# Loads issued step by step from ScalarE, chunk 2 ahead at two mixtures, and the output in four pieces

### What is the reference?

```python
x = x + 0.5 * ffn(layernorm(x))       # F, two layers of the code below
x = x + ssm(layernorm(x))             # S
x = x + 0.5 * ffn(layernorm(x))       # F
x = x + 0.5 * moe(layernorm(x))       # M
x = x + unit(layernorm(x))            # U
x = x + 0.5 * moe(layernorm(x))       # M

# a layer of ffn
q, k, v = split(shift_token(x) @ wqkv)
q, k = l2norm(q) * qs, l2norm(k) * ksc
q = q * cos * scale + rotate_half(q) * sin * scale
k = k * cos / scale + rotate_half(k) * sin / scale
x = x + local_attention(q, k, v) @ wo
h = layernorm(shift_token(x)) @ w1 + b1
x = x + (a * gelu(g)) @ w2 + b2       # a, g are the halves of h

# moe
probs = softmax(xf @ w_router)
topk_w, topk_idx = top_k(probs, 2)    # of 8 experts
out = sum over the two experts of topk_w * (gelu(xf @ w1[e] + b1[e]) @ w2[e] + b2[e])

# unit (the kernel keeps only what reaches the output)
u, v = silu(rms_norm(x) @ u_w.T + u_b), silu(rms_norm(x) @ v_w.T + v_b)
x = (u * v * t_zero) @ o_w.T + o_b + x
```

### Which lines change?

Loads: SyncE loads only the first two chunks of tokens, the first chunk's rotary tables (in four pieces, behind the first tokens), the mask and the router. All others are issued by ScalarE at the end of its steps 0 to 14 of the first F block. The semaphore of a chunk's tables counts four pieces. Order: rank(0, 0), rank(0, 2) and in the unit rank(1, 1) stand earlier in the lists; the unit takes the third chunk's output and tokens ahead of the fourth's. GpSimd copies the rows of all four tiles for the first of the two experts before those for the second, and each half waits for its own copy of the rows. Output: one transfer for each chunk, once that chunk is updated.

```diff
         @block.sync
-            for c in range(NCH):
+            def load_tokens(c):
                 sp.dma_start(X[:, c * C:(c + 1) * C], ins["x"][:, c * C:(c + 1) * C]).then_inc(x_in[c], 16)
-            sp.wait_ge(x_in[1], 16)
-            sp.dma_start(ROT[:, :, 0:C], ins["rot"][:, :, 0:C]).then_inc(rot_in[0], 16)
+
+            load_tokens(0)
+            sp.wait_ge(x_in[0], 16)
+            for k in range(4):
+                sp.dma_start(ROT[:, k, 0:C], ins["rot"][:, k, 0:C]).then_inc(rot_in[0], 16)
+            load_tokens(1)
             sp.dma_start(OT[:, 0:3].rearrange("p h n -> p (h n)"), ins["mask"]).then_inc(mask_in, 16)
-            sp.dma_start(ROT[:, :, C:2 * C], ins["rot"][:, :, C:2 * C]).then_inc(rot_in[1], 16)
-            sp.dma_start(WM[0], ins["wm"][0]).then_inc(wm_in[0], 16)
-            sp.dma_start(SSMP[:, 0:SSM_COLS], ins["ssm"][:, 0:SSM_COLS]).then_inc(ssm_in, 16)
-            for c in range(2, NCH):
-                sp.dma_start(ROT[:, :, c * C:(c + 1) * C], ins["rot"][:, :, c * C:(c + 1) * C]).then_inc(rot_in[c], 16)
-            sp.dma_start(WA[1], ins["wa"][1]).then_inc(wa_in[1], 16)
-            sp.dma_start(WM[1], ins["wm"][1]).then_inc(wm_in[1], 16)
             sp.dma_start(WR, ins["mwr"]).then_inc(wrc, 16)
...
-            x_whole(sp, len(plan))
-            sp.dma_start(out, X).then_inc(x_out, 16)
-            sp.wait_ge(x_out, 16)
+            for c in range(NCH):
+                sp.wait_ge(x_moe, NCH + c + 1)
+                sp.dma_start(out[:, c * C:(c + 1) * C], X[:, c * C:(c + 1) * C]).then_inc(x_out, 16)
+            sp.wait_ge(x_out, 16 * NCH)
...
         TensorE, end of ffn
                 hidden(6, s, 0)
+                if run:
+                    rank(0, 0)
                 pe.wait_ge(copied, 2 * n)
...
                 transpose_out(31, n - 1, s, 0)
-                if run:
-                    rank(0, 0)
                 output(7, s)
...
         TensorE, unit
                 enter(1)
-                up(2, range(3))
+                up(2, range(2))
                 rank(1, 1)
-                up(2, range(3, 4))
-                up(3)
+                up(2, range(2, 4))
+                up(3, range(2))
                 down(2)
+                up(3, range(2, 4))
+                enter(2)
                 down(3)
-                enter(2)
                 rank(1, 2)
...
         ScalarE, in each step of ffn
+                    if run == 0:
+                        later_loads(s)
...
+            def later_loads(s):
+                def tokens(c):
+                    act.dma_start(X[:, c * C:(c + 1) * C], ins["x"][:, c * C:(c + 1) * C]).then_inc(x_in[c], 16)
+                def table(c, k):
+                    act.dma_start(ROT[:, k, c * C:(c + 1) * C], ins["rot"][:, k, c * C:(c + 1) * C]).then_inc(rot_in[c], 16)
+                if s == 0:
+                    table(1, 0)
+                    table(1, 2)
+                if s == 1:
+                    table(1, 1)
+                    table(1, 3)
+                if s in (2, 3):
+                    tokens(s)
+                if s == 3:
+                    act.dma_start(SSMP[:, 0:SSM_COLS], ins["ssm"][:, 0:SSM_COLS]).then_inc(ssm_in, 16)
+                if s == 4:
+                    act.dma_start(WM[0], ins["wm"][0]).then_inc(wm_in[0], 16)
+                if 4 <= s < 12:
+                    table(s // 4 + 1, (0, 2, 1, 3)[s % 4])
+                if s == 12:
+                    act.dma_start(WA[1], ins["wa"][1]).then_inc(wa_in[1], 16)
+                if s == 14:
+                    act.dma_start(WM[1], ins["wm"][1]).then_inc(wm_in[1], 16)
...
         VectorE, end of ffn and mixture
                 divide(n - 1)
-                gate(6, gg - 2, 0)
                 if run:
                     rank(0, 0)
+                gate(6, gg - 2, 0)
                 residual(7, gg - 1)
...
                     pick(0, 2)
                     moments(0, 2)
+                    rank(0, 2)
                 else:
                     ssm_normed(1, 0)
                 mlp_residual(7, gg - 1)
...
                 if moe == 0:
-                    rank(0, 2)
                     pick(0, 3)
...
         VectorE, unit
                 pick(1, 1)
+                rank(1, 1)
                 scaled(3)
-                rank(1, 1)
                 gates(2)
+                added(2)
                 gates(3)
-                added(2)
-                added(3)
                 pick(1, 2)
                 moments(1, 2)
                 rank(1, 2)
+                added(3)
                 pick(1, 3)
...
         GpSimd, mixture
-                    pool.wait_ge(xtok_done, 2 * k + 2)
                     pool.wait_ge(rank_dve, RANK_STEPS * (k + 1))
-                    for t in range(c * TILES, (c + 1) * TILES):
-                        for j in range(2):
+                    for j in range(2):
+                        pool.wait_ge(xtok_done, 2 * k + 1 + j)
+                        for t in range(c * TILES, (c + 1) * TILES):
                             nc.gpsimd.indirect_dma_start(
```

More of the change, by code:

```diff
@@ L350, in ssm_norm @@
             return SN_ORDER.index((c, p)) + 1
-        def x_whole(eng, k):
-            if k == 0:
-                for c in range(NCH):
[L356 to L366, removed]
         def after(eng, s, n):
@@ L411, in _ @@
         def _(sp):
-            for c in range(NCH):
+            def load_tokens(c):
                 sp.dma_start(X[:, c * C:(c + 1) * C], ins["x"][:, c * C:(c + 1) * C]).then_inc(x_in[c], 16)
-            sp.wait_ge(x_in[1], 16)
-            sp.dma_start(ROT[:, :, 0:C], ins["rot"][:, :, 0:C]).then_inc(rot_in[0], 16)
-            sp.dma_start(OT[:, 0:3].rearrange("p h n -> p (h n)"), ins["mask"]).then_inc(mask_in, 16)
-            sp.dma_start(ROT[:, :, C:2 * C], ins["rot"][:, :, C:2 * C]).then_inc(rot_in[1], 16)
-            sp.dma_start(WM[0], ins["wm"][0]).then_inc(wm_in[0], 16)
-            sp.dma_start(SSMP[:, 0:SSM_COLS], ins["ssm"][:, 0:SSM_COLS]).then_inc(ssm_in, 16)
-            for c in range(2, NCH):
-                sp.dma_start(ROT[:, :, c * C:(c + 1) * C], ins["rot"][:, :, c * C:(c + 1) * C]).then_inc(rot_in[c], 16)
-            sp.dma_start(WA[1], ins["wa"][1]).then_inc(wa_in[1], 16)
-            sp.dma_start(WM[1], ins["wm"][1]).then_inc(wm_in[1], 16)
+            load_tokens(0)
[3 more added lines that the diff above has]
+            load_tokens(1)
+            sp.dma_start(OT[:, 0:3].rearrange("p h n -> p (h n)"), ins["mask"]).then_inc(mask_in, 16)
             sp.dma_start(WR, ins["mwr"]).then_inc(wrc, 16)
@@ L1647, in rotate @@
                     if run == 0 and s < HP * NCH and s % HP == 0:
-                        dve.wait_ge(rot_in[c], 16)
+                        dve.wait_ge(rot_in[c], 64)
                     after(dve, rot_sum, n)
@@ L2035, in cosine @@
                 if n < HP * NCH and n % HP == 0:
-                    pool.wait_ge(rot_in[c], 16)
+                    pool.wait_ge(rot_in[c], 64)
                 pool.wait_ge(copied, 2 * n + 2)
```

### What did one profiled run look like?

The page is one execution under the profiler, slowest core; times in us unless marked ns, Lnnn a source line. Parts: engine busy times, 40 slices in busy tenths (PEclk is TensorE's granted clock), DMA queues, the critical chain, the costliest instruction groups (busy, mean ns, idle before and its releaser), DMA issues.

```text
span 1160.4 us, 26015 instructions
## 1 busy us (share of the span) xinstructions
PE 995.0 (86%) x9072; PEld 628.4 (54%) x9072; DVE 720.3 (62%) x1657; ACT 682.5 (59%) x1311; POOL 513.6 (44%) x392
## 2 busy tenths in 40 slices
PE   4699999999998877789999999998919977836995
PEld 1355555555555356355555555555419974526985
DVE  0578677778776544477777767768674432674441
ACT  2576686686684562566676676574516654724661
POOL 2455456556432524455454454352554540363441
PEclk9799999999999977899999999999959997867997
DMA  9544444454434600444443444343422222021223
GB/s 354 122 115 112 95 91 110 97 125 111 104 82 103 73 1 3 92 111 113 109 111 90 95 111 94 91 111 75 177 64 62 66 81 58 21 62 51 66 63 121
DMA packets 89087, 109.99 MB, mean 95 GB/s; under 512 B 20128, under 2 KB 74144, under 8 KB 88064
## 3 DMA queue, kind: packets, MB, share of 16 engines
q1 hardware_dynamic: 84128, 97.35, 35.0%
q0 software_dynamic: 4544, 9.35, 2.3%
q10 hardware_dynamic: 288, 1.63, 0.3%
HBM read 62.66 MB, written 12.07 MB: 64 GB/s over the span
## 4 chain that ended last, share of the span: by engine, by line
PE 64%; ACT 15%; issue 7%; DVE 5%; DMA 4%; POOL 3%; SPq 1%; DVEq 0%; ACTq 0%; POOLq 0%
PE banks L607 7%; PE banks L954 6%; PE banks L964 6%; PE banks L680 5%; PE banks L694 5%; PE banks L638 3%; PE banks L769 3%; PE banks L687 3%; PE banks L655 3%; POOL moe_rows L2022 2%; PE banks L744 2%; PE banks L739 2%; PE banks L663 2%; ACT arena L1201 2%; ACT arena L1206 2%
## 5 line engine op out<-in xcount | busy, mean ns | idle before, releaser
L2050 POOL TENSOR_TENSOR arena<-arena 128x1024 f32<-128x1024 f32 x64 | 150.9, 2358 | 325.1 <-DVE arena L1650 322.2
L2039 POOL TENSOR_TENSOR arena<-arena 128x1024 f32<-128x1024 f32 x64 | 151.0, 2359 | 41.7 <-ACT arena L1201 41.7
L1642 DVE TENSOR_REDUCE arena<-banks 128x4 f32<-128x512 f32 x128 | 82.4, 686 | 95.3 <-PE banks L638 95.2
L1193 ACT ACTIVATE arena<-banks,arena 128x512 f32<-128x512 f32 x128 | 80.6, 680 | 91.8 <-PE banks L687 91.4
L607 PE MATMUL banks<-arena 128*128 128x512 f32 x256 | 128.6, 627 | 6.7 <-DVE arena L1542 5.9
L2029 POOL DMA_INDIRECT moe_outs<-arena x78 | 80.8, 1036 | 99.1 <-DVE arena L1892 91.0
L1385 ACT ACTIVATE arena<-banks,arena 128x128 f32<-128x128 f32 x312 | 89.3, 370 | 57.1 <-PE banks L954 56.8
L2022 POOL DMA_INDIRECT moe_rows<-arena x64 | 62.9, 983 | 97.3 <-DVE arena L1623 75.6
L1650 DVE TENSOR_TENSOR arena<-arena 128x1024 f32<-128x1024 f32 x64 | 78.1, 1220 | 27.7 <-DMA arena<-arena 27.7
L1206 ACT ACTIVATE arena<-banks 128x1024 f32<-128x1024 f32 x64 | 65.6, 1025 | 46.0 <-PE banks L607 45.1
L964 PE MATMUL banks<-arena 128*128 x624 | 86.3, 281 | 4.3 <-ACT arena L1385 4.1
(11 more groups left out here) (220 smaller groups left out, 1913.7 us busy)
## 6 DMA issues: line engine op xcount, KB each, us to landing
arena<-arena SPq DMA_DIRECT2D x256, 128.0 KB, 3.8
arena<-rstd SPq DMA_DIRECT2D x128, 256.0 KB, 4.3
arena<-moe_rows SPq DMA_DIRECT2D x78, 64.5 KB
arena<-in_rot SPq DMA_DIRECT2D x4, 1024.0 KB, 11.3
arena<-in_mw SPq DMA_DIRECT2D x2, 2048.0 KB, 11.7
arena<-moe_outs SPq DMA_DIRECT2D x16, 256.0 KB, 4.6
arena<-ssm_a SPq DMA_DIRECT2D x4, 512.0 KB, 6.5
arena<-ssm_kernel SPq DMA_DIRECT2D x2, 1024.0 KB, 12.1
```

Source lines behind the costliest of these rows:

```text
L2039: nc.gpsimd.tensor_tensor(TA[:, n % 2], RAW, ROTV[:, :, 0, c * C:(c + 1) * C], ALU.mult).then_inc(cos_done, 1)
L2050: nc.gpsimd.tensor_tensor(TA[:, n % 2], TA[:, n % 2], TB, ALU.add).then_inc(rot_sum, 1)
```

### How long did it take before?

| | before |
|---|---|
| median of 3 runs, lowest to highest | 1160.94 us, 1160.2 to 1164.77 |
| the profiled execution: its own time, its span | 1162.35 us, 1160.4 us |
| TensorE (PE) busy | 995.0 us, 86% |
| VectorE (DVE), ScalarE (ACT), GpSimd (POOL) busy | 720.3 us, 682.5 us, 513.6 us |
| window 22 to 34 us: PE busy, granted clock | 3.21 of 12.00 us, 0.64 |
| window 34 to 60 us: PE, ACT busy, granted clock | 21.14, 15.89 of 26.00 us, 0.86 |
| window 60 to 90 us: PE, ACT busy | 27.41, 22.31 of 30.00 us |
| window 120 to 150 us: PE, ACT busy | 29.71, 19.85 of 30.00 us |
| row copies L2022 on POOL | x64, mean 983 ns, from 819.5 to 1047.2 us |
| POOL idle before L2022 | 97.3 us, of it 75.6 us ended by DVE L1623 |
| transfers landed in the first 60 us | 13.91 MB |

### What did the forecast say?

The prediction took the chain of waits as the bound, with TensorE nearly saturated from 90 us on. 7.2 - 2.5 + 2.1 + 2 + 1 = 9.8 us off 1160.94 gave 1151.1 us; it predicted 1150.5 us, range 1144.5 to 1156.5.

### Did it help?

Run time stayed within half a per cent, down by 0.47%.

| | before | after |
|---|---|---|
| median of ten runs, lowest to highest | 1160.57 us, 1157.99 to 1166.84 | 1155.08 us, 1153.13 to 1161.44 |
| ratio of the times, 95% interval | | 0.9953, 0.9933 to 0.9972 |
| span of the profiled execution | 1160.4 us | 1152.9 us |
| first swap of halves, from its last issue to its landing | 10.99 us | 4.64 us |
| swap of step 3 (the fourth), the same | 4.24 us | 7.63 us |

The kernel is 0.5% faster, 5.5 us by the medians, where 10 us were forecast. The two profiled executions differ by 7.5 us, 2 us more than the medians.

A forecast was written before the change was run, and what follows sets the result against it.

The forecast's parts named there:

- the band that had been given 0.12: Whole kernel: a time within 0.5% of the kernel before, given a chance of 0.12.
- The start: First swap of rotary halves, no longer behind the table and weight loads: about 7.2 us less, nothing overlapping it.
- The charge: First steps: ScalarE issues eighteen transfers, 0.62 us each, 11 us in all, mostly hidden; 2.5 us added.
- the way to the other side: First steps: ScalarE's issues fully on the chain (11 us), late loads delay swaps 3 us more; ends at 1163 us.
- The first mixture: GpSimd's row copies of chunks 2 and 3 start ahead of three VectorE operations: 2.1 us less.
- The unit and the second mixture: In the unit, chunk 2's tokens no longer wait for chunk 3's output: about 2.3 us, counted as 2 us.
- The output: End of the kernel: 4.3 us follow the last addition; with a quarter of the bytes left, 1 us less.

### Why was the prediction right in its direction and its range, and too large?

The kernel got faster, 1155.08 us against 1160.57 us (ratio 0.9953, 0.9933 to 0.9972); 1150.5 us with 1144.5 to 1156.5 us had been given, twice the gain that came. A gain of over 0.5%, which had been given a chance of 0.84, did not come: by the ratio it is 0.47%, just within the band that had been given 0.12.

**The start, the step that failed.** An F block works in steps, and each step swaps the halves of its rotary values by four transfers that SyncE issues and that the next step waits for. The forecast took 7.2 us off the first swap and charged 2.5 us for eighteen transfers that ScalarE issues. The first was nearly right: the swap lands 4.64 us after its last issue where it took 10.99 us, and the next step begins 6.2 us earlier; this lead over the kernel before is 6.3 us by the fourth step. The charge was of the wrong kind. It counted ScalarE's time for issuing and not what those transfers carry. That late loads hold up a swap, by 3 us, was named only as the way to the other side and left out of the sum. At the end of step 3, the fourth, ScalarE sends for 610.5 KB (last tokens and state space parameters) at 46.92 and 47.31 us, and SyncE issues the next swap from 47.35 us on. That swap lands 7.63 us after its last issue where the kernel before needed 4.24 us, so 3.4 us are lost. TensorE is busy for only 0.41 us from 56 to 60 us, and behind this stall its granted clock is at its lower level of 1.2 GHz (0.57 between 58 and 66 us, as an average), and two pairs of matmuls on the chain take 2.07 and 2.02 us where they took 1.14 and 1.11 us: another 1.8 us. The lead of 6.3 us is 0.7 us by step 7: the start gave 0.7 us where 4.7 us (7.2 less 2.5) had been counted. This is the main cause of why the whole gave only half of the forecast, and it was shown by moving these two loads by one step: with both issued after step 2 the swap of step 3 takes 4.07 us, the clock is 1.00 in that stretch, the lead stays at 6.8 us, and the kernel takes 1149.83 us (ratio to before 0.9900, 0.9867 to 0.9933). ScalarE still issues all eighteen in that kernel, so their issuing takes nothing off the lead that can be seen, though one takes ScalarE 0.33 to 0.7 us. What is left of the lead is itself unsure: four executions with the same first F block kept 0.1, 0.7, 1.1 and 1.5 us of it. With the new loads alone, as the change has them, the kernel took 1158.01 us (ratio 0.9986, 0.9963 to 1.0009).

The Trainium skill, page "DMA: Bandwidth & Descriptors", section "Issuing engines are not separate DMA queues", has it that transfers started by different engines run on the same 16 DMA engines and interleave. This case's traces agree: loads from ScalarE made a swap from SyncE 3.4 us slower, and transfers from SyncE made the row copies of GpSimd land after 3.2 us instead of 2.3 us (next paragraph).

**The first mixture, 2.1 us forecast, nothing found.** The ranks of the third chunk were put ahead of the last addition of the F block, and the forecast let GpSimd run through both last chunks from there. The ranks do end earlier. But the addition is then 1.8 to 2.3 us late, and the fourth chunk, which depends on it, is the one GpSimd waits for: it is ready 0.65 us too late for a row without a stop. What is left at GpSimd's last copy, 1.0 us, goes in its landing, 3.22 us instead of 2.31 us: it now falls among SyncE's eight transfers that clear rows of the same array and that start once the last ranks are out. In the kernel before, copies among them had a median of 3.2 us to landing and those ahead of them 2.3 us. That is read from the traces and no run moved the clearing alone. With the ranks put back, GpSimd's last copy came 1.24 us later and the experts' first matmul 0.28 us later; with GpSimd's old loop put back, that matmul came 0.26 us earlier. With all new orders alone, the first expert output was 0.24 us later than before.

**The unit and the second mixture, 2 us forecast.** In the trace of the changed kernel GpSimd's last row copy gains 1.1 us between the fourth chunk's update (2.84 us early) and its own start (3.96 us early). With the new orders alone and with the two loads moved it gains 0.35 and 0.36 us, and with the loads alone, where nothing was changed here, 0.33 us. The third chunk's ranks end 4.06 us early, those of the fourth only 0.46 us, by the same exchange: its addition was put behind the third chunk's ranks. The term was too large by half at the least; the traces do not show surely that anything was gained.

**The output, 1 us forecast, 1.6 us found.** 2.7 us follow the last addition where 4.3 us did. With the output alone in four pieces the trace shows 2.8 us, and the kernel took 1157.61 us (ratio 0.9978, 0.9949 to 1.0006).

**The sum.** Of the 7.5 us between the two profiled executions, 0.7 us is the start, at most 1.1 us the row copies of the second mixture and 1.6 us the output. Another 2.2 us appears between the end of the first F block and the second one, where nothing was changed, and the rest mostly in the second mixture's experts. In other kernels that do the same work there, the same stretches moved by as much: with the output alone, which is the kernel before but for its last 10 us, the lead over the kernel before grew from 0.8 to 2.1 us between the two F blocks, and with the ranks put back, which is the changed kernel up to there, it stayed at 1.5 us. So these 4 us cannot be counted as the change's. The three terms make some 3.4 us; what gives the other 2 of the 5.5 us between the medians is not shown. The three parts alone took 2.0 (loads), 2.0 (orders) and 2.4 us (output) off the median of before. Their sum, 6.4 us, is near the 5.5 us of the whole; for the orders alone the ratio says 0.9953 (0.9930 to 0.9975), more than the medians and more than the 1.1 us at most that the traces show, and that difference is not explained.

### What carries over to other kernels?

A load that is moved out of the way of one transfer is put in the way of another: look for the next transfer that an engine will wait for, whichever engine issues the load, and issue large loads well ahead of it. Here the same loads cost the swap 3.4 us when they were issued within 0.5 us ahead of it, and nothing when they were issued 4.6 to 5.7 us ahead. That one step's difference was worth 5.3 us by the medians, as much as the whole change. Where two chunks follow each other through one slow issuer, bringing the first ahead at the second's cost only changes which of them is waited for; work out when the last one is ready, and what else is on the transfer engines when it goes out. A price for a moved transfer has two parts, the time to issue it and the bytes that then share the transfer engines.

### What did the runs show of the hardware that was not expected?

- A swap stalled for 3.4 us cost a further 1.8 us by TensorE's clock: in the changed kernel the stretch of 58 to 66 us had 0.57 of full clock on average after TensorE had been busy 0.41 of 4.00 us, and 1.00 after 3.84 of 4.00 us, with the two loads moved.
- GpSimd's row copies land 2.3 us after their issue by themselves and 3.2 us (median) among SyncE's clearing transfers of 64.5 KB, in the kernel before.
- The same work moves by some microseconds from one execution to the next. The first mixture's experts took, from the first to the last output copy on GpSimd, 75.6 us in the kernel before and 75.4 us with the loads alone, but 80.3 us with the output alone and 80.1 us with the two loads moved, with the same program in that stretch. The longer ones lose about 1 us at every sixth tile. What it is was not found. A profiled span is therefore a poor witness for gains of 2 us: with the output alone it was 1163.3 us, in a kernel whose median is 1157.61 us.
- Between the first and the second F block the lead of the changed kernel went from 0.7 to 2.9 us where the program is the same; the kernel before had the granted clock at 0.57 from 406 to 410 us and 0.53 from 464 to 475 us, the changed one 1.00 and 0.69. With the output alone the same stretch of 406 to 410 us had 1.00 as well, in a program that is the same up to there and ran 0.8 us earlier. So in executions less than a microsecond apart the half-clock stretches fell on different work.
